# The route stage of an attention and expert kernel with fewer small VectorE instructions

## Chip, core and metric

The kernel runs on one core of a Trainium2 chip. The metric is the device time of one execution in microseconds (us).

## What is computed

The reference is one pre-norm transformer layer in fp32 on x of shape (4, 1024, 128): attention with 16 heads of width 8 and rotary positions, then a layer of 8 experts of which each token takes the one with the highest score.

```python
x = x + attention(layernorm(x), Wq, Wk, Wv, Wo)
xn = layernorm(x)
scores = einsum('bsh,he->bse', xn, wr) + br
expert_id = argmax(scores, axis=-1)                       # the first of equal ones
h = gelu(einsum('bsh,ehf->ebsf', xn, w1) + b1)            # 128 -> 512
y = einsum('ebsf,efh->ebsh', h, w2) + b2                  # 512 -> 128
out = x + y[expert_id]
```

## The kernel before

Four stages follow one another, each a block of programs for the five engines with a barrier behind it: the projection (`project_inputs`), the attention (`attend`), the route stage (`route`) and the expert stage (`expert_ffn`). The change lies in `route` and in the helper `row_norms`, which the projection also calls, once for each of the 4 batches with 8 tiles of 128 tokens.

The route stage takes 8 half batches of 512 tokens, 4 tiles (BT) of 128 each; k = 2b + h counts them. One half batch goes through these steps:

1. TensorE turns the raw heads (`turn_heads`, L973), VectorE divides by the softmax sums (`context`, L820 and L825), TensorE turns the result back (`transpose_context`, L980), ScalarE copies it (`copy_context`, L936), and TensorE multiplies by Wo (`times_wo`, L988).
2. VectorE adds the residual (`residual`, L835) and normalises the rows: statistics, variance plus epsilon, the square root on ScalarE (L941), the reciprocal (L173) and one Newton step in four small instructions (L175 to L181). A small copy writes the tokens' numbers beside the rows (L840); four instructions write the normalised rows (L842).
3. TensorE turns these (L995), ScalarE copies them (L945), TensorE forms the scores (`score_rows`, L1005).
4. VectorE chooses (`choose`): bias added (L854), highest score, equality, ties broken by a falling weight, one expert left (L856 to L864).
5. TensorE counts with triangular and full matrices of ones how many earlier tokens took the same expert (`rank_rows`, L1012 to L1015). The count so far of earlier half batches enters through `taken_bf`. VectorE adds the first place of each expert's region (L870), keeps the chosen one (L872), and reduces and casts it to the slot (L875, L880).
6. GpSimd sends the rows to their slots in memory by four indirect DMAs (L797).

The order on each queue is written by hand. TensorE does, for each half batch, `transpose_rows` and `score_rows` of the one before, `transpose_context` of this one, `rank_rows` of the one before, `times_wo` of this one and `turn_heads` of the next. VectorE does `context` of this one, `choose` of the one before and `residual` of this one. The first two half batches are written out; the others run in a loop over the batch on VectorE, ScalarE, GpSimd and SyncE, TensorE loops over b = 1, 2, and inside a loop an address or a waited value that depends on b comes from a register. A round below is the way from one residual add (L835) to the next.

At the start VectorE makes three constants (L810 to L812), for which TensorE waits. The raw heads of the first two half batches are waited for at the end of the attention. Behind the last half batch a product sums the tokens of each expert (L1043), VectorE works out from it the experts' padded regions (L906 to L930), and SyncE and ScalarE send filler rows behind each region (L766). The stage ends when these have landed.

## Time and profile before

| | us |
|---|---|
| median of 3 runs | 1014.37 |
| lowest and highest | 1011.82, 1016.59 |
| profiled execution | 1016.58 |
| its span in the profile | 1014.1 |
| TensorE busy in the span | 889.8 (88%) |
| VectorE busy | 773.2 (76%) |
| ScalarE busy | 635.8 (63%) |
| GpSimd busy | 153.3 (15%) |

The profile records one execution. The projection fills about the first 78 us, the attention goes on to about 792, the route stage to about 904, and the rest is the expert stage. PE is TensorE's multiplication and PEld its weight load, which overlap; DVE is VectorE, ACT ScalarE, POOL GpSimd, SP SyncE; a name with q behind it is the engine's queue (registers, branches, DMA issues). Idle time in brackets names the instruction whose end ended it. A row of the busy times by stretch names the stretch, its length, the busy time (and instructions) of PE, PEld, DVE, ACT and POOL, the mean granted clock, the DMA engines' share and the GB/s moved. The granted clock is given as a share of TensorE's 2.4 GHz; the lower of its two levels is 1.2 GHz.

### The profile page before, as it was taken

What the parts mean: (1) busy time and instruction counts of PE and PEld (TensorE: products, weight loads), DVE (VectorE), ACT (ScalarE), POOL (GpSimd) and SP (SyncE); (2) the same over time, 40 slices, a digit from 0 to 9 for tenths busy, and PEclk for the clock granted to TensorE, in tenths of its full rate; (3) what the DMA queues carried; (4) which work ended last, traced back from release to release, by engine and by line L of the source; (5) the groups of instructions that cost most, each with busy time, mean ns of one, the idle gap of its engine ahead of it and who ended that gap; (6) DMA issues with size and microseconds to landing.
All of it is one profiled execution on the core that took longest, in us unless ns stands there. A gap on an engine that the chain in (4) does not pass through costs nothing. (4 is left out here: it accounts for less than half of the span.)

```text
span 1014.1 us, 19752 instructions
## 1 busy us (share of the span) xinstructions
PE 889.8 (88%) x5265; PEld 304.7 (30%) x5266; DVE 773.2 (76%) x1134; ACT 635.8 (63%) x1212; POOL 153.3 (15%) x274
## 2 busy tenths in 40 slices
PE   4634799999999999999999999999998687629896
PEld 2310112222222222222222222222211576519875
DVE  6929779999999999999989999899960367635543
ACT  2230278888888888888888888888888211104332
POOL 4550000000000000000000000000000034314444
PEclk9775589999999999999999999999999666559999
DMA  4456131423414324143241332413331644136663
GB/s 114 177 156 192 49 106 31 120 75 86 123 51 112 85 74 129 50 106 90 69 137 49 100 96 64 137 51 98 105 91 73 204 128 138 46 108 198 185 181 99
DMA packets 61137, 108.61 MB, mean 107 GB/s; under 512 B 20026, under 2 KB 35773, under 8 KB 54992
## 3 DMA queue, kind: packets, MB, share of 16 engines
q1 hardware_dynamic: 57712, 101.37, 34.9%
q0 software_dynamic: 2816, 6.32, 1.7%
q10 hardware_dynamic: 576, 0.53, 0.2%
q8 instruction: 15, 0.25, 0.1%
q14 instruction: 18, 0.15, 0.1%
HBM read 82.86 MB, written 25.84 MB: 107 GB/s over the span
## 5 line engine op out<-in xcount | busy, mean ns | idle before, releaser
L540 DVE TENSOR_REDUCE neg_max<-m_ps 128x1 f32<-128x1024 f32 x512 | 601.5, 1218 | 66.0 <-PE m_ps L602 64.7
L576 ACT ACTIVATE probs<-s_ps 128x512 f32<-128x512 f32 x1024 | 554.0, 598 | 143.5 <-PE s_ps L621 138.6
L621 PE MATMUL s_ps<-exp_q,exp_k 75*128 75x512 bf16 x1024 | 313.8, 389 | 3.6 <-ACT probs L576 3.6
L632 PE MATMUL o_ps<-probs,v_sb 128*9 128x512 f32 x2048 | 271.0, 601 | 0.9 <-ACT probs L576 0.7
L602 PE MATMUL m_ps<-max_k,max_q 56*128 56x512 bf16 x1024 | 172.3, 401 | 30.6 <-DVE neg_max L540 16.4
L621 PEld LDWEIGHTS s_ps<-exp_q,exp_k 75*128 75x128 bf16 x1024 | 60.4, 97 | 295.2 <-ACT probs L576 289.7
L515 POOL TENSOR_TENSOR neg_pieces<-neg_t,zero_row 128x32 bf16<-128x32 f32 x32 | 8.0, 250 | 638.3 <-DVE neg_t L546 638.3
L602 PEld LDWEIGHTS m_ps<-max_k,max_q 56*128 56x128 bf16 x1024 | 48.6, 93 | 182.0 <-issue 115.3
L1167 DVE TENSOR_TENSOR pre<-h_ps,b_sb 128x512 f32<-128x512 f32 x40 | 27.6, 691 | 49.6 <-PE h_ps L1216 48.9
L632 PEld LDWEIGHTS o_ps<-probs,v_sb 128*9 128x9 f32 x2048 | 30.5, 88 | 107.6 <-ACT probs L576 88.8
L1216 PE MATMUL h_ps<-x_t,up 128*128 128x128 f32 x320 | 46.3, 290 | 7.8 <-DMA up<-w 7.0
L1194 ACT COPY x_t<-xt_ps 128x128 f32<-128x128 f32 x40 | 10.6, 265 | 62.3 <-PE xt_ps L1227 61.2
L1234 PE MATMUL y_ps<-w_sb,hid 128*128 x320 | 45.6, 286 | 0.8 <-DVE final L1181 0.7
L1216 PEld LDWEIGHTS h_ps<-x_t,up 128*128 128x128 f32 x320 | 40.4, 198 | 12.2 <-issue 10.3
L1150 POOL DMA_INDIRECT out<-final,row_in x40 | 39.9, 998 | 21.2 <-POOL gate_pool L1147 19.2
L1234 PEld LDWEIGHTS y_ps<-w_sb,hid 128*128 128x128 f32 x320 | 39.3, 193 | 4.1 <-issue 1.3
L379 PE MATMUL qk_ps<-xn_t,wqk_sb 128*128 128x512 f32 x32 | 24.9, 949 | 16.1 <-ACT xn_t L345 16.1
L1201 ACT ACTIVATE hid<-pre 128x512 f32<-128x512 f32 x40 | 25.2, 630 | 19.7 <-DVE pre L1167 19.7
L797 POOL DMA_INDIRECT sorted_rows<-rows,slot x32 | 31.2, 976 | 9.0 <-issue 8.1
L973 PE MATMUL ct_ps<-ident_sb,raw 128*128 128x128 f32 x128 | 27.2, 402 | 3.6 <-DVE taken_bf L812 3.6
L810 DVE CAST before_sb<-before_f 128x256 bf16<-128x256 f32 x1 | 0.3, 293 | 37.9 <-PEq L401 37.9
L353 ACT COPY v_stage<-v_ps 128x128 f32<-128x128 f32 x32 | 5.8, 307 | 35.9 <-PE v_ps L385 22.2
(114 smaller groups left out, 442.8 us busy)
## 6 DMA issues: line engine op xcount, KB each, us to landing
max_q<-q_parts SPq DMA_DIRECT2D x68, 192.0 KB
max_k<-k_parts SPq DMA_DIRECT2D x68, 192.0 KB
up<-w SPq DMA_DIRECT2D x40, 256.0 KB, 2.8
exp_q<-q_parts SPq DMA_DIRECT2D x48, 192.0 KB
exp_k<-k_parts SPq DMA_DIRECT2D x48, 192.0 KB
ctx_raw<-ctx_sb SPq DMA_DIRECT2D x32, 256.0 KB, 2.0
raw<-ctx_raw SPq DMA_DIRECT2D x8, 1024.0 KB, 5.8
row_in<-sorted_rows SPq DMA_DIRECT2D x40, 128.5 KB, 2.5
```

Of the source, the lines that this page charges most:

```text
L540: nc.vector.tensor_reduce(neg_max[:, hf, col:col + 1], m_ps[u % 2][:], mybir.AxisListType.XY, ALU.max, negate=True).then_inc(m_free, 1)
L576: nc.scalar.activation(probs[t % 2][:, j, :], s_ps[s_bank(par, n)][:], ACT.Exp, scale=QK_SCALE).then_inc(exp_done, 1)
L602: last = nc.tensor.matmul(m_ps[u % 2][:, kh, :], max_q[par][rows, j, qc * P:(qc + 1) * P], max_k[par][rows, j, kh * HALF:(kh + 1) * HALF], ...
L621: nc.tensor.matmul(s_ps[s_bank(par, n)][:], exp_k[par][0:SCORE_ROWS, j, kc * P:(kc + 1) * P], exp_q[par][0:SCORE_ROWS, j, hf * HALF:(hf + ...
L632: last = nc.tensor.matmul(o_ps[j * QUAD:j * QUAD + VW, :], v_sb[par][:, kc, j, :], probs[t % 2][:, j, :], start=(kc == 0), stop=(kc == TIL ...
L797: nc.gpsimd.indirect_dma_start(sorted_rows, bass.IndirectOffsetOnAxis(ap=slot[h][:, c:c + 1], axis=0), rows[h][:, c, :], None).then_inc(se ...
L973: last = nc.tensor.transpose(ct_ps[:, c * NG + g, :], raw[h][:, g, c * P:(c + 1) * P], ident_sb[:])
L1150: nc.gpsimd.indirect_dma_start(out, bass.IndirectOffsetOnAxis(ap=token, axis=0), final[p][:], None, bounds_check=B * S - 1, oob_is_err=Fal ...
L1167: nc.vector.tensor_tensor(pre[p % 2][:], h_ps[p % 2][:], b1_sb[:, bass.ds(e, 1), :].rearrange("p o c -> p (o c)").unsqueeze(2).to_broadcas ...
L1201: nc.scalar.activation(hid[p % 2][:], pre[p % 2][:], ACT.Gelu).then_inc(hid_ready, 1)
L1216: last = nc.tensor.matmul(h_ps[p % 2][:, f, :], up[p][:, f * P:(f + 1) * P], x_t[p][:], start=True, stop=True)
L1234: last = nc.tensor.matmul(y_ps[q % 2][:, 0:D], hid[q % 2][:, f, :], w2_sb[:, bass.ds(e, 1), f, :].rearrange("p o d -> p (o d)"), start=(f ...
```

## The change

- `row_norms`: the Newton step takes three instructions instead of four. Two of them are scalar_tensor_tensor (input op constant, then op second input).
- The token numbers are written once at the start of the stage, into eight row buffers instead of two, one for each half batch.
- The bias is added by a product in front of the scores: one row of ones (weights) times the bias row (moving), in fp32, into the same PSUM region. VectorE's bias add goes.
- The first place of each expert is added by a product too: a full matrix of ones times `plan_bf`, which holds the first places divided by 128 in bf16. VectorE's add goes.
- The running count is kept in bf16 only, so that its fp32 add and the cast are one instruction, which now stands behind the rank.
- The loops of the route stage on VectorE, ScalarE, GpSimd and TensorE are written out, so that addresses and waited values are constants. The wait for the sent rows ahead of the residual add goes; the one ahead of the slot's cast stays.

The diff, with context cut:

```diff
@@ -147,7 +147,7 @@
 
-NORM_STEPS = 7
+NORM_STEPS = 6
 
@@ -172,14 +172,12 @@
     dve.wait_ge(step, count + 3)
-    dve.tensor_tensor(tmp, rstd, rstd, ALU.mult).then_inc(step, 1)
+    dve.scalar_tensor_tensor(tmp, rstd, -0.5, rstd, ALU.mult, ALU.mult).then_inc(step, 1)
     dve.wait_ge(step, count + 4)
...
     dve.wait_ge(step, count + 5)
-    dve.tensor_scalar(tmp, tmp, -0.5, 1.5, ALU.mult, ALU.add).then_inc(step, 1)
+    dve.scalar_tensor_tensor(rstd, tmp, 1.5, rstd, ALU.add, ALU.mult).then_inc(step, 1)
     dve.wait_ge(step, count + 6)
-    dve.tensor_tensor(rstd, rstd, tmp, ALU.mult).then_inc(step, 1)
-    dve.wait_ge(step, count + 7)
 
@@ -694,16 +692,16 @@
         gate_pool = sb("gate_pool3", [P, 2])
-        rows = [sb(f"rows{p}", [P, BT, ROW]) for p in range(2)]
+        rows = [sb(f"rows{k}", [P, BT, ROW]) for k in range(2 * B)]
         xn_t = sb("xn_t3", [P, HALF])
...
         chosen = [sb(f"chosen{p}", [P, BT, E], BF16) for p in range(2)]
-        taken = sb("taken", [P, E])
+        slot_f = sb("slot_f", [P, BT])
+        plan_bf = sb("plan_bf", [P, E], BF16)
         taken_add = sb("taken_add", [P, E])
...
         place = sb("place", [P, BT, E])
-        slot_f = sb("slot_f", [P, BT])
         slot = [sb(f"slot{p}", [P, BT], U32) for p in range(2)]
@@ -752,10 +748,13 @@
         plan_step = sem("plan_step")
+        slot_step = sem("slot_step")
+        var_ready = sem("var_ready3")
+        sqrt_done = sem("sqrt_done3")
         block = ctx.enter_context(nc.Block())
...
         NB = 2 * B
-        ROUTE_STEPS = 8
+        ROUTE_STEPS = 5
         SENT = 16 * BT
@@ -795,11 +794,11 @@
                     nc.gpsimd.indirect_dma_start(sorted_rows, bass.IndirectOffsetOnAxis(ap=slot[h][:, c:c + 1], axis=0),
-                                                 rows[h][:, c, :], None).then_inc(sent[h], 16)
+                                                 rows[k][:, c, :], None).then_inc(sent[h], 16)
 
...
                 send(0, h)
-            with pool.Fori(1, B) as b:
+            for b in range(1, B):
                 for h in range(2):
@@ -808,9 +807,12 @@
             nc.vector.tensor_copy(before_sb[:], before_f[:]).then_inc(consts, 1)
-            nc.vector.memset(taken[:], 0.0).then_inc(consts, 1)
+            nc.vector.tensor_scalar(plan_bf[:], plan_sb[:, 0:E], 1.0 / P, None, ALU.mult).then_inc(consts, 1)
             nc.vector.memset(taken_bf[:], 0.0).then_inc(consts, 1)
-            dve.wait_ge(consts, 3)
+            for k in range(NB):
+                nc.vector.tensor_copy(rows[k][:, :, 2 * D:ROW].bitcast(U32),
+                                      tokens_sb[:, BT * k:BT * (k + 1)].unsqueeze(2)).then_inc(consts, 1)
+            dve.wait_ge(consts, 3 + NB)
 
@@ -829,21 +831,14 @@
                 dve.wait_ge(o_ready, k + 1)
-                if not (isinstance(b, int) and b == 0):
-
-                    dve.wait_ge(sent[h], SENT * b)
-                nc.vector.tensor_tensor(rows[h][:, :, D:2 * D], o_ps[:], x_all[:, bass.ds(2 * BT * b + BT * h, BT), :],
+                nc.vector.tensor_tensor(rows[k][:, :, D:2 * D], o_ps[:], x_all[:, BT * k:BT * (k + 1), :],
                                         ALU.add).then_inc(res_ready, 1)
...
                 row_norms(nc.vector, norm_step, k * (NORM_STEPS + 1) + 1, var_ready, sqrt_done, k,
-                          rows[h][:, :, D:2 * D], stats, mv, rstd[:, :], norm_tmp[:, :], gate[:, :])
-                nc.vector.tensor_copy(rows[h][:, :, 2 * D:ROW].bitcast(U32), tokens_of(b, h))
+                          rows[k][:, :, D:2 * D], stats, mv, rstd[:, :], norm_tmp[:, :], gate[:, :])
                 for c in range(BT):
-                    nc.vector.tensor_scalar(rows[h][:, c, 0:D], rows[h][:, c, D:2 * D], mv[:, c, 0:1], rstd[:, c:c + 1],
+                    nc.vector.tensor_scalar(rows[k][:, c, 0:D], rows[k][:, c, D:2 * D], mv[:, c, 0:1], rstd[:, c:c + 1],
                                             ALU.subtract, ALU.mult).then_inc(xn_ready, 1)
-
-            def tokens_of(b, h):
-                return tokens_sb[:, bass.ds(2 * BT * b + BT * h, BT)].unsqueeze(2)
 
@@ -851,30 +846,25 @@
                 dve.wait_ge(score_ready, k + 1)
-                nc.vector.tensor_tensor(score[:], score_ps, br_sb[:].unsqueeze(1).to_broadcast(wide), ALU.add).then_inc(route_step, 1)
+                nc.vector.tensor_reduce(best[:], score_ps, AX_X, ALU.max).then_inc(route_step, 1)
                 dve.wait_ge(route_step, s + 1)
+                nc.vector.tensor_tensor(score[:], score_ps, best[:].unsqueeze(2).to_broadcast(wide), ALU.is_equal).then_inc(route_step, 1)
+                dve.wait_ge(route_step, s + 2)
+                nc.vector.tensor_tensor(score[:], score[:], tie_sb[:].unsqueeze(1).to_broadcast(wide), ALU.mult).then_inc(route_step, 1)
+                dve.wait_ge(route_step, s + 3)
                 nc.vector.tensor_reduce(best[:], score[:], AX_X, ALU.max).then_inc(route_step, 1)
-                dve.wait_ge(route_step, s + 2)
-                nc.vector.tensor_tensor(score[:], score[:], best[:].unsqueeze(2).to_broadcast(wide), ALU.is_equal).then_inc(route_step, 1)
-                dve.wait_ge(route_step, s + 3)
-                nc.vector.tensor_tensor(score[:], score[:], tie_sb[:].unsqueeze(1).to_broadcast(wide), ALU.mult).then_inc(route_step, 1)
                 dve.wait_ge(route_step, s + 4)
-                nc.vector.tensor_reduce(best[:], score[:], AX_X, ALU.max).then_inc(route_step, 1)
-                dve.wait_ge(route_step, s + 5)
                 nc.vector.tensor_tensor(chosen[h][:], score[:], best[:].unsqueeze(2).to_broadcast(wide), ALU.is_equal).then_inc(chosen_ready, 1)
...
                 nc.vector.tensor_reduce(taken_add[:], chosen[h][:].rearrange("p c e -> p e c"), AX_X, ALU.add).then_inc(route_step, 1)
-                dve.wait_ge(route_step, s + 6)
-                nc.vector.tensor_tensor(taken[:], taken[:], taken_add[:], ALU.add).then_inc(route_step, 1)
                 dve.wait_ge(rank_ready, k + 1)
-                nc.vector.tensor_tensor(place[:], rank_ps, plan_sb[:, 0:E].unsqueeze(1).to_broadcast(wide), ALU.add).then_inc(route_step, 1)
-                dve.wait_ge(route_step, s + 8)
-                nc.vector.tensor_tensor(place[:], place[:], chosen[h][:], ALU.mult).then_inc(plan_step, 1)
-                dve.wait_ge(plan_step, 3 * k + 1)
-                nc.vector.tensor_copy(taken_bf[:], taken[:]).then_inc(plan_step, 1)
-                nc.vector.tensor_reduce(slot_f[:], place[:], AX_X, ALU.add).then_inc(plan_step, 1)
-                dve.wait_ge(plan_step, 3 * k + 3)
-                if not (isinstance(b, int) and b == 0):
+                nc.vector.tensor_tensor(place[:], rank_ps, chosen[h][:], ALU.mult).then_inc(plan_step, 1)
+                dve.wait_ge(route_step, s + 5)
+                nc.vector.tensor_tensor(taken_bf[:], taken_bf[:], taken_add[:], ALU.add).then_inc(plan_step, 1)
+                dve.wait_ge(plan_step, 2 * k + 2)
+                nc.vector.tensor_reduce(slot_f[:], place[:], AX_X, ALU.add).then_inc(slot_step, 1)
+                dve.wait_ge(slot_step, k + 1)
+                if b > 0:
 
@@ -884,7 +874,7 @@
             residual(0, 1)
-            with dve.Fori(1, B) as b:
+            for b in range(1, B):
                 context(b, 0)
@@ -894,7 +884,7 @@
 
-            p0 = 3 * NB
+            p0 = 2 * NB
             steps = [p0]
@@ -949,7 +939,7 @@
             square_root(0, 1)
-            with act.Fori(1, B) as b:
+            for b in range(1, B):
                 copy_rows(b - 1, 1)
@@ -992,7 +982,7 @@
                     pe.wait_ge(xn_ready, BT * k + c + 1)
-                    last = nc.tensor.transpose(n_ps[:, c * P:(c + 1) * P], rows[h][:, c, 0:D], ident_sb[:])
+                    last = nc.tensor.transpose(n_ps[:, c * P:(c + 1) * P], rows[k][:, c, 0:D], ident_sb[:])
                 last.then_inc(xn_tp, 1)
@@ -1001,8 +991,9 @@
                     pe.wait_ge(slot_ready, k)
+                nc.tensor.matmul(score_ps, before_f[0:1, 1, :], br_sb[0:1, :].unsqueeze(1).to_broadcast([1, BT, E]), start=True, stop=False)
                 for c in range(BT):
-                    last = nc.tensor.matmul(score_ps[:, c, :], xn_t[:, c * P:(c + 1) * P], wr_sb[:], start=True, stop=True)
+                    last = nc.tensor.matmul(score_ps[:, c, :], xn_t[:, c * P:(c + 1) * P], wr_sb[:], start=False, stop=(c == BT - 1))
                 last.then_inc(score_ready, 1)
@@ -1012,10 +1003,11 @@
                     nc.tensor.matmul(rank_ps[:, d:BT, :], before_sb[:, 1, :], chosen[h][:, 0:BT - d, :], start=False, stop=False)
+                nc.tensor.matmul(rank_ps, before_sb[:, 1, :], plan_bf[:].unsqueeze(1).to_broadcast([P, BT, E]), start=False, stop=False)
                 nc.tensor.matmul(rank_ps, before_sb[:, 1, :], taken_bf[:].unsqueeze(1).to_broadcast([P, BT, E]),
...
 
-            pe.wait_ge(consts, 3)
+            pe.wait_ge(consts, 3 + NB)
             def block_of(this, before, after):
@@ -1031,7 +1023,7 @@
             block_of((0, 1), (0, 0), (1, 0))
-            with pe.Fori(1, B - 1) as b:
+            for b in range(1, B - 1):
                 block_of((b, 0), (b - 1, 1), (b, 1))
```

## Rows read from the trace of the kernel before

**Rows 1.** Busy times by stretch, the route stage.

```profile
790.00:904.00 114.00, 72.54 (x361) 62.06 (x361) 66.94 (x323) 12.29 (x25) 32.85 (x41) 0.61 0.41 128
```

**Rows 2.** Time line, sixth round, looped: start, length (us), engine, line, operation [idle before].

```profile
857.36 0.69 DVE L835 TENSOR_TENSOR rows<-o_ps,x_all 128x512 f32<-128x512 f32 x1 [1.20 <-PE o_ps L988]
860.66 0.16 DVE L181 TENSOR_TENSOR rstd<-rstd,norm_tmp 128x4 f32<-128x4 f32 x1
860.96 0.38 DVE L840 COPY rows<-tokens_sb 128x4 uint32 x1
861.03 1.11 DVE L842 TENSOR_SCALAR rows<-rows,mv,rstd 128x128 f32<-128x128 f32 x4
...
863.20 1.77 PE L1005 MATMUL r_ps<-wr_sb,xn_t 128*128 128x8 f32 x8 [0.68 <-ACT xn_t L945]
865.00 0.19 DVE L854 TENSOR_TENSOR score<-r_ps,br_sb 128x32 f32<-128x32 f32 x1 [1.67 <-PE r_ps L1005]
...
865.95 0.59 ACT L936 COPY mixed_t<-a_ps 128x512 f32<-128x512 f32 x1 [2.80 <-PE a_ps L980]
866.37 0.21 PE L1012 MATMUL r_ps<-chosen,before_sb 128*128 128x32 bf16 x1 [0.46 <-DVE chosen L864]
866.59 2.08 PE L988 MATMUL o_ps<-wo_sb,mixed_t 128*128 128x128 f32 x8
868.92 0.69 DVE L835 TENSOR_TENSOR rows<-o_ps,x_all 128x512 f32<-128x512 f32 x1 [1.19 <-PE o_ps L988]
```

**Rows 3.** Time line, first round, unlooped, and the fifth's Wo product.

```profile
802.01 0.69 DVE L835 TENSOR_TENSOR rows<-o_ps,x_all 128x512 f32<-128x512 f32 x1 [3.96 <-PE o_ps L988]
...
805.32 0.16 DVE L181 TENSOR_TENSOR rstd<-rstd,norm_tmp 128x4 f32<-128x4 f32 x1
...
805.59 1.11 DVE L842 TENSOR_SCALAR rows<-rows,mv,rstd 128x128 f32<-128x128 f32 x4
807.76 1.06 PE L1005 MATMUL r_ps<-wr_sb,xn_t 128*128 128x8 f32 x8 [0.68 <-ACT xn_t L945]
...
810.40 2.08 PE L988 MATMUL o_ps<-wo_sb,mixed_t 128*128 128x128 f32 x8
812.51 0.69 DVE L835 TENSOR_TENSOR rows<-o_ps,x_all 128x512 f32<-128x512 f32 x1 [1.02 <-PE o_ps L988]
...
855.12 2.08 PE L988 MATMUL o_ps<-wo_sb,mixed_t 128*128 128x128 f32 x8
```

**Rows 4.** Time line, fourth round, ahead of its product with Wo.

```profile
843.07 0.58 ACT L936 COPY mixed_t<-a_ps 128x512 f32<-128x512 f32 x1 [1.66 <-PE a_ps L980]
...
843.93 0.21 PE L1012 MATMUL r_ps<-chosen,before_sb 128*128 128x32 bf16 x1 [0.90 <-DVE chosen L864]
...
844.09 2.05 PE L988 MATMUL o_ps<-wo_sb,mixed_t 128*128 128x128 f32 x8
```

**Rows 5.** Time line, start of the route stage.

```profile
792.58 0.29 DVE L810 CAST before_sb<-before_f 128x256 bf16<-128x256 f32 x1 [37.94 <-PEq L401]
...
792.98 3.68 PE L973 MATMUL ct_ps<-ident_sb,raw 128*128 128x128 f32 x16 [3.63 <-DVE taken_bf L812]
```

**Rows 6.** Groups of instructions: what, xcount | busy us, mean ns | idle.

```profile
L1005 PE MATMUL r_ps<-wr_sb,xn_t 128*128 128x8 f32 x64 | 12.2, 319 | 5.4 <-ACT xn_t L945 5.4
L1015 PEld LDWEIGHTS r_ps<-taken_bf,before_sb 128*128 128x128 bf16 x8 | 0.8, 104 | 0.0
L621 PEld LDWEIGHTS s_ps<-exp_q,exp_k 75*128 75x128 bf16 x1024 | 60.4, 97 | 295.2 <-ACT probs L576 289.7 <-issue 4.1
```

**Rows 7.** Time line, VectorE in the projection's last batch.

```profile
66.58 0.69 DVE L318 CAST qk_pieces<-qk_rot 128x1024 bf16<-128x1024 f32 x1 [5.04 <-DMA q_parts<-qk_pieces]
```

**Rows 8.** Time line, tail of the route stage.

```profile
890.28 0.19 DVE L870 TENSOR_TENSOR place<-r_ps,plan_sb 128x32 f32<-128x32 f32 x1
...
891.25 0.19 PE L1043 MATMUL r_ps<-taken_bf,before_sb 128*128 128x8 bf16 x1 [1.01 <-DVE slot L880]
```

**Rows 9.** Waits of SyncE's queue, stage's end: total us, times, longest.

```profile
SPq L676 <- DMA sorted_rows<-spare_sb: 4.7, 1, 4.7
```

More of the change, by code:

```diff
@@ L739, in route @@
         norm_step = sem("norm_step3")
-        var_ready = sem("var_ready3")
-        sqrt_done = sem("sqrt_done3")
         xn_ready = sem("xn_ready3")
```

## The prediction

> **What bounds the kernel now.** I first took the busy times by stretch to see how long the route stage is: 114.0 of the span's 1014.1 us, with TensorE at a mean clock share of 0.61 and VectorE busy 66.9 us [rows 1]. No engine is full there, so the stage is a chain of waits and busy shares tell nothing. Then I read the time line of one looped round, from one residual add (L835) to the next [rows 2]: VectorE adds the residual at 857.36, has the norm at 860.66, starts the normalised rows at 861.03; TensorE turns them, ScalarE copies, TensorE starts the scores at 863.20 (1.77 us), then turns the mixed heads, ScalarE copies them at 865.95, and TensorE starts the product with Wo at 866.59, which releases the next residual at 868.92. The round is 11.56 us. VectorE's choice of an expert starts at 865.00, beside the heads' transposes. VectorE then stands idle 1.19 us before the next residual [rows 2], so of the small instructions behind the score only those ahead of the rank product can matter to a round.
>
> Which of the two waits ends last before the Wo product? ScalarE's copy ends at 865.95 + 0.59 = 866.54, the Wo product starts 0.05 later; the rank products start at 866.37 and need about 0.2 us to issue [rows 2]. The copy decides there. In one round (the fourth) the transposes ran at the full clock and the copy ended at 843.07 + 0.58 = 843.65, while the rank products only started at 843.93 and Wo at 844.09 [rows 4]: there the choice decides.
>
> **The parts, one by one** (us; minus is gained).
>
> *One norm instruction fewer.* The four small instructions at L175 to L181 become three. They depend on one another, and the pitch of one (its length and the gap to the next) is 0.20: from L181 to the normalised rows it is 805.59 - 805.32 = 0.27 [rows 3], and the token copy between them takes 861.03 - 860.96 = 0.07 of it [rows 2]. (In the loop the copy follows L181 by 0.30, as it reads at a register's address.) On the path of all 8 half batches: 8 x -0.20 = -1.6. No scalar_tensor_tensor stands in the trace. From below I take it as no longer than the tensor_tensor of 0.16; from above, as 0.19 like the 32-element bias add at 865.00 [rows 2], which would cost 2 x 0.03 x 8 = +0.5. I take nothing more, as the operands have 4 elements.
>
> The same helper runs 4 times in the projection, with 8 columns for 4. There VectorE works through nearly without a gap until at the last batch it waits 5.04 us for a transfer of the pieces [rows 7]. The transfers start when the batches before them are ready, so most of the shift should come through: bounds 0 and -0.9; I take 3 x -0.2 = -0.6.
>
> *Token numbers written once.* In the unlooped half batch L181 to L842 is 805.59 - 805.32 = 0.27 [rows 3], in the looped one 861.03 - 860.66 = 0.37 [rows 2]; without the copy a pitch of 0.20 is left. So 2 x -0.07 and 6 x -0.17, together -1.15.
>
> *The price of it at the start.* TensorE waits for all constants. Now there are three instructions, from 792.58 to the first transpose at 792.98, 0.40 us [rows 5]. After the change there are eight token copies and one more scaling, less one clearing. Two small instructions that don't wait for each other start 0.07 to 0.08 apart (token copy 860.96, next 861.03 [rows 2]): (8 + 1) x 0.08 = +0.7. Nothing hides this: the raw heads are loaded before the stage begins. Bounds: 9 x 0.03 = +0.3 as if they came at the pace of the clearings that fit between the cast of 0.29 and TensorE's start, and 9 x 0.19 = +1.7 if each waits out the one before.
> The Trainium skill, "VectorE: DVE Perf Modes", section "The DRAIN you can't avoid", says that the next operation starts only when the pipe is empty; by that the nine would take their full length each, about +1.6 instead of +0.7. The pair above started 0.07 apart with 0.38 us of length, so the trace speaks against it here.
>
> *Loops written out.* In the loop the residual add reads x_all at a register's address. From the Wo product's start to the residual is 868.92 - 866.59 = 2.33 in the loop and 812.51 - 810.40 = 2.11 without one [rows 2, 3]; the round before that has 857.36 - 855.12 = 2.24 [rows 2, 3]. The six looped ones lie between these two, 0.13 to 0.22 above the unlooped: 6 x -0.165 = -1.0. The removed wait for the sent rows had long been met: those rows left two rounds, over 20 us, before. Nothing else of a looped round is longer than in the unlooped one: the product with Wo takes 2.08 in both [rows 2, 3]. More straight code brings more instruction fetches; the unlooped first rounds show no gap from them, so nothing. Bounds: -1.3 and 0.
>
> *The bias as a product.* This is the part that costs. It stands behind the wait for ScalarE's copy and ahead of the score products, so it lies wholly on the path: it delays the scores, the heads' transposes queued behind it on TensorE and with them the copy and Wo. One fp32 product is two load and multiply pairs (4 products, 8 entries). In the first round eight pairs take 1.06 [rows 3], the higher of the clock's two levels, 2.4 GHz, and in the looped one shown 1.77, nearly all of it the lower, 1.2 GHz [rows 2]; over all rounds 64 pairs take 12.2 us, 0.19 each [rows 6]. 8 rounds x 2 x 0.19 = +3.05; bounds 16 x 1.06/8 = +2.1 and 16 x 1.77/8 = +3.5.
> It has one row of weights instead of 128. Weight loads of bf16 take 97 ns with 75 rows (L621) and 104 with 128 (L1015) [rows 6], so few rows do not make it cheap.
> The Trainium skill, "TensorE: Matmul & The Clock Gate", section "LDWEIGHTS (loading the stationary operand)", says that the columns and not the rows set the time. By rows the term would be near zero and the whole change would give about -4.3; by columns it is the +3.05 above. The trace agrees with the columns.
>
> *The bias add gone from VectorE, first places in a product.* Scores come out of PSUM with the bias, so the chosen experts are ready one instruction of 0.19 [rows 2] and its gap sooner, 0.22. One more bf16 product for the rank costs some 0.05. In seven rounds the copy decides and nothing is gained; where the choice decides, as in the fourth, Wo starts 0.22 - 0.05 sooner, -0.17 (in the sum -0.2). What follows the rank (add of places, running count, cast) runs in VectorE's idle 1.19, so nothing in a round.
>
> *The tail.* Behind the last half batch this chain is alone. Bias add -0.22. From the first instruction after the rank (890.28) to the count product (891.25) it is 0.97 [rows 8]. After: the product with chosen and, 0.08 behind it, the running count, ready at 0.28; the reduction 0.21; the slot's cast 0.22: 0.71, so -0.26. One more rank product +0.05. Sum about -0.45. The stage's end follows: the filler rows go out once their places are known from the count, and SyncE waits 4.7 us for them to land [rows 9], which shifts as a whole.
>
> **Sum.** -1.6 - 0.6 - 1.15 + 0.7 - 1.0 + 3.05 - 0.2 - 0.45 = -1.25. The profiled execution took 1016.58 us (span 1014.1): it would be 1015.3. It is the slowest of those shown (median 1014.37, lowest 1011.82); the change against the median gives 1013.1 us. A difference under 0.5%, about 5 us, is what a measurement of this kernel cannot tell from no change.
>
> **Rivals.**
> A. *TensorE's clock falls better.* The first round, with fast scores, took 812.51 - 802.01 = 10.5 (residual to residual), the looped one shown, with slow ones, 11.56 [rows 2, 3], of which 0.3 is loop and token copy: 0.8 is the clock. The mean of 0.19 us a pair [rows 6] lies between these rounds' 0.13 and 0.22, so some five of eight rounds are slow. The change shortens VectorE's part ahead of the scores by 0.37, in which TensorE idles. If four rounds change sides, 4 x -0.8 = -3.2, and 4 x 2 x -0.1 for the bias pairs: -1.25 - 4.0 gives 1009.1. Against it: the mean clock share of 0.61 over the stage [rows 1] is near the lower level, so high stretches are short and a shift need not catch the scores. Chance 0.14.
> B. *The clock falls worse, and the bias product is the step that pays.* It puts two pairs between a rise of the clock and the scores. If the three fast rounds become slow, 3 x +0.8 and 16 pairs at 0.22 (+0.5) stand against -1.25: +1.65, 1016.0, slower than before. It decides from the second round that changes sides on. For it: where the scores were fast, in the first round, the product with Wo 2.6 us later was back at 2.08, as in the slow one [rows 2, 3]; a high level does not last a round. Against: the gap ahead of it gets shorter. Chance 0.20.
> C. *The change gains nothing on VectorE.* Start copies at full length (+1.0 more), fused instructions at 0.19 (+0.5), projection gain hidden behind its transfer (+0.6): +0.85, 1015.2. For it: a transfer does end last in the projection. Chance 0.13.
> D. *The one-row product is nearly free.* Total -4.3, 1010.1. Only the pairs of the trace speak against it, and these are clear. Chance 0.03.
>
> **How the numbers follow.** Forecast 0.50 with its own range 1011 to 1015.5. All cases but the far ends of A and B stay within 5 us of 1014.4; what is left is the spread of the runs, 1011.8 to 1016.6. Faster by over 0.5%: most of A's lower half and a little of D and of the forecast's tail, 0.13. Slower by over 0.5%: B's tail, 0.05. Range 1009 to 1016.6.
>
> **What would show it.** Right: first transpose 0.7 later after the stage's start; the last norm instruction to the normalised rows 0.20 everywhere; Wo to residual 2.11 in all rounds; ten pairs ahead of the score's reader, 1.3 or 2.2 long, and rank products that start before the copy ends by 0.3 or more; count product 0.97 after the rank becomes 0.7. Wrong: rounds all of one clock level (A, B), a bias product of under 0.1 (D), start copies at their full length (C), or gaps named "issue" in the written-out rounds. The forecast is wrong if the route stage changes by more than 2 us in either direction at the same clock levels.

## The result

| us | before | after |
|---|---|---|
| median of 22 runs each | 1012.65 | 1007.24 |
| lowest and highest | 1009.95, 1017.12 | 1004.23, 1014.47 |
| span of the profiled execution | 1014.1 | 1005.5 |
| projection, up to the attention's start | 78.28 | 77.53 |
| attention, unchanged code | 714.30 | 710.85 |
| route stage | 111.59 | 108.04 |
| the 7 rounds between the 8 residual adds | 78.65 | 75.17 |

The change makes the kernel faster: the ratio is 0.995 with a 95% interval of 0.9935 to 0.9964, or 5.4 us by the medians. The forecast was -1.25 us, 1013.1, and its range ended at 1009.0. So it was wrong. Of the distance to 1007.24, 1.7 us are the kernel before, whose median over 22 runs lies so much under that of the three shown (1014.37).

The terms that were counted can be read in the time line of the changed kernel. First the start of the stage (start, length, engine, line, operation, idle before), to set beside [rows 5]:

```profile
788.38 0.29 DVE L809 CAST before_sb<-before_f 128x256 bf16<-128x256 f32 x1 [37.94 <-PEq L399]
788.59 0.17 DVE L810 TENSOR_SCALAR plan_bf<-plan_sb 128x8 bf16<-128x8 f32 x1
788.67 0.16 DVE L813 COPY rows<-tokens_sb 128x4 uint32<-128x4 uint32 x1
788.70 0.06 DVE L811 MEMSET taken_bf<- 128x4 uint32 x1
788.74 0.59 DVE L813 COPY rows<-tokens_sb 128x4 uint32<-128x4 uint32 x7
...
789.39 3.68 PE L963 MATMUL ct_ps<-ident_sb,raw 128*128 128x128 f32 x16 [4.25 <-DVE rows L813]
```

The seven token copies behind the first take 0.59 us together; TensorE starts 1.01 after the stage's first instruction, against 0.40. Now one round, the fourth, to set beside [rows 2, 3]:

```profile
830.51 0.69 DVE L834 TENSOR_TENSOR rows<-o_ps,x_all 128x512 f32<-128x512 f32 x1 [1.20 <-PE o_ps L978]
...
833.01 0.18 DVE L173 RECIPROCAL rstd<-norm_tmp 128x4 f32<-128x4 f32 x1 [0.27 <-ACT norm_tmp L931]
833.22 0.16 DVE L175 SCALAR_TENSOR_TENSOR norm_tmp<-rstd 128x4 f32<-128x4 f32 x1
833.41 0.16 DVE L177 TENSOR_TENSOR norm_tmp<-norm_tmp,mv 128x4 f32<-128x4 f32 x1
...
833.61 0.16 DVE L179 SCALAR_TENSOR_TENSOR rstd<-norm_tmp,rstd 128x4 f32<-128x4 f32 x1
833.81 1.11 DVE L840 TENSOR_SCALAR rows<-rows,mv,rstd 128x128 f32<-128x128 f32 x4
...
835.98 0.40 PE L994 MATMUL r_ps<-br_sb,before_f 1*128 1x32 f32 x2 [0.68 <-ACT xn_t L935]
...
836.32 1.06 PE L996 MATMUL r_ps<-wr_sb,xn_t 128*128 128x8 f32 x8
...
837.41 0.19 DVE L849 TENSOR_REDUCE best<-r_ps 128x4 f32<-128x32 f32 x1 [1.30 <-PE r_ps L996]
...
838.00 0.58 ACT L926 COPY mixed_t<-a_ps 128x512 f32<-128x512 f32 x1 [2.07 <-PE a_ps L970]
...
838.56 0.21 PE L1003 MATMUL r_ps<-chosen,before_sb 128*128 128x32 bf16 x1 [0.60 <-DVE chosen L857]
...
838.75 2.05 PE L978 MATMUL o_ps<-wo_sb,mixed_t 128*128 128x128 f32 x8
...
840.84 0.69 DVE L834 TENSOR_TENSOR rows<-o_ps,x_all 128x512 f32<-128x512 f32 x1 [1.20 <-PE o_ps L978]
```

The round takes 10.33. From the reciprocal to the normalised rows it is 0.80, Wo to residual 2.09, and the bias product delays the scores by 0.34. The scores take 1.06, which is the clock's higher level. Here are those of rounds one to three, five and six, and of the last half batch (TensorE's rows of the time line):

```profile
803.05 1.50 PE L996 MATMUL r_ps<-wr_sb,xn_t 128*128 128x8 f32 x8
...
814.36 1.88 PE L996 MATMUL r_ps<-wr_sb,xn_t 128*128 128x8 f32 x8
...
826.00 1.06 PE L996 MATMUL r_ps<-wr_sb,xn_t 128*128 128x8 f32 x8
...
846.66 1.06 PE L996 MATMUL r_ps<-wr_sb,xn_t 128*128 128x8 f32 x8
...
857.00 1.06 PE L996 MATMUL r_ps<-wr_sb,xn_t 128*128 128x8 f32 x8
...
878.80 1.88 PE L996 MATMUL r_ps<-wr_sb,xn_t 128*128 128x8 f32 x8
```

With the fourth (above) and the seventh (1.15 at 867.52), five of the seven rounds have their scores at or near the high level; the kernel before has three (1.06, 1.06, 1.18), and 1.52 to 1.88 in the others. This is where the forecast missed.

The granted clock, set beside the starts of the scores, shows how a round comes by its level. Here are three stretches of the kernel before and three of the changed one (columns as in [rows 1], the clock third from the end). Each goes nearly from one change of the clock to the next:

```profile
825.90:829.10 3.20, 1.64 (x11) 0.99 (x8) 2.62 (x15) 0.20 (x1) 1.84 (x2) 1.00 0.59 151
829.30:839.40 10.10, 8.53 (x41) 7.72 (x41) 6.10 (x33) 1.32 (x3) 3.83 (x5) 0.50 0.37 129
839.60:842.80 3.20, 2.41 (x16) 1.87 (x16) 2.16 (x8) 0.58 (x1) 0.02 (x1) 1.00 0.80 189
```

```profile
854.80:858.00 3.20, 2.40 (x15) 1.85 (x16) 1.97 (x6) 0.58 (x1) 0.38 (x1) 1.00 0.15 49
858.20:864.80 6.60, 6.21 (x34) 5.58 (x32) 4.35 (x26) 0.79 (x2) 3.33 (x5) 0.50 0.11 40
865.00:868.20 3.20, 1.94 (x13) 1.47 (x13) 2.28 (x6) 0.58 (x1) 0.52 (x1) 1.00 0.17 62
```

| us | clock falls at | scores start at |
|---|---|---|
| before, rounds 1 to 7 | 808.7, 819.0, 829.2, 842.9, 853.1, 863.4, 873.6 | 807.76, 818.56, 829.88, 841.47, 852.32, 863.20, 874.92 |
| after, rounds 3 to 7 | 827.4, 837.6, 847.9, 858.1, 868.3 | 826.00, 836.32, 846.66, 857.00, 867.52 |

The falls of these rows lie 10.2 or 10.3 apart, but for one gap of 13.7 before. In the kernel before the scores start every 10.8 to 11.7, so each time later against the fall: 0.9 ahead of it (1.06 long), 0.4 ahead (1.52), 0.7 behind it (1.88), and after the long gap 1.4, 0.8 and 0.2 ahead and 1.3 behind (1.06, 1.18, 1.77, 1.87). In the changed kernel they start every 10.3 to 10.5, 1.4 ahead of the fall in the third round and still 0.8 ahead in the seventh. During the low stretches TensorE does the Wo product and turns the next raw heads, and the clock rises again within that work or up to 0.7 us behind it. Ahead of a fall it has done the rows' transposes and, in the fast rounds, the scores. What makes the clock rise and fall where it does was not tried.

Last, the tail, to set beside [rows 8], and the busy times by stretch (columns as in [rows 1]):

```profile
882.24 0.19 DVE L861 TENSOR_TENSOR place<-r_ps,chosen 128x32 f32<-128x32 f32 x1 [0.19 <-PE r_ps L1007]
...
882.98 0.19 PE L1035 MATMUL r_ps<-taken_bf,before_sb 128*128 128x8 bf16 x1 [0.78 <-DVE slot L870]
```

```profile
790.00:904.00 114.00, 75.89 (x395) 64.14 (x394) 61.18 (x281) 13.17 (x28) 32.87 (x41) 0.62 0.43 133
```

The mean granted clock of the stretch is 0.62 against 0.61 in [rows 1]. The mean hides what changed: which products get the high level.

### The profile page after: what moved, and what is told of

It is laid out like the page before. It is cut to its first block and busy times, and to the rows that moved or that the text cites. A ratio compares the mean times of both kernels' runs of the same rounds, so it can differ in the third digit from the quotient of the medians.

```text
span 1005.5 us, 19586 instructions
## 1 busy us (share of the span) xinstructions
PE 884.8 (88%) x5289; PEld 304.4 (30%) x5290; DVE 767.7 (76%) x1098; ACT 635.8 (63%) x1212; POOL 153.3 (15%) x274
## 5 line engine op out<-in xcount | busy, mean ns | idle before, releaser
L630 PEld LDWEIGHTS o_ps<-probs,v_sb 128*9 128x9 f32 x2048 | 30.5, 88 | 106.8 <-ACT probs L574 89.7
L377 PE MATMUL qk_ps<-xn_t,wqk_sb 128*128 128x512 f32 x32 | 22.3, 862 | 17.6 <-ACT xn_t L343 17.6
L963 PEld LDWEIGHTS ct_ps<-ident_sb,raw 128*128 128x128 f32 x128 | 26.8, 226 | 5.2 <-DVE rows L813 5.2
```

What stands on the lines that cost most here:

```text
L630: last = nc.tensor.matmul(o_ps[j * QUAD:j * QUAD + VW, :], v_sb[par][:, kc, j, :], probs[t % 2][:, j, :], start=(kc == 0), stop=(kc == TIL ...
L963: last = nc.tensor.transpose(ct_ps[:, c * NG + g, :], raw[h][:, g, c * P:(c + 1) * P], ident_sb[:])
```

## Where the profile pair's time went

The seven rounds, summed, from before to after:

| part of a round | before | after | difference | forecast for seven |
|---|---|---|---|---|
| reciprocal to normalised rows (norm, token copy) | 8.38 | 5.67 | -2.71 | -2.4 |
| Wo product to residual add | 15.80 | 14.76 | -1.04 | -1.0 |
| bias product, start to the scores' start | 0 | 2.57 | +2.57 | +2.7 |
| scores' start to the choice's start | 10.59 | 9.02 | -1.57 | 0 |
| choice's start to Wo product | 10.99 | 10.17 | -0.82 | -0.2 |
| rest | | | +0.09 | 0 |
| sum | 78.65 | 75.17 | -3.48 | -0.9 |

The first three rows are the instructions that the change touches. The fourth has the same eight products on both sides, so it is the clock. The fifth needs both: in four rounds instead of one the transposes of the mixed heads are fast and the copy is early, so that the shorter choice can pay, and these rounds take 1.33, 1.34, 1.33 and 1.43 where the others take 1.52 to 1.59 (the one such round of before took 1.52, as its choice was longer).

## The experiments

**Two controls, and two parts alone.** e1 is the kernel before, e2 the changed one, both unchanged.

> The kernel before, profiled once more. Theory C (clock): route stage (start of its first cast to the first clearing of the expert stage, 111.6 us in the profile before) within 1.5 us of that, with three or fewer of the seven full rounds showing scores of about 1.06 us; rounds split into 10.5 to 11.0 and 11.5 to 11.8 by that alone. Theory N (the attention really got shorter by the norm's new form): attention, 714.3 us in the profile before and 710.8 after, comes out at 714 again. Theory R (the attention's 3.5 us is spread between executions): anything from 710 to 716.

> The changed kernel, profiled once more. C: again four or more of the seven rounds with scores of about 1.06 us and a route stage of 107.5 to 109; rival S (the written-out code itself is faster than counted, whatever the clock): the same stage length even if the fast rounds are fewer. N: attention 711 again; R: anything from 710 to 716. Time against before about 0.995.

e3 is the kernel before with only the loops of the route stage written out:

```diff
-            with dve.Fori(1, B) as b:
+            for b in range(1, B):
```

(likewise on ScalarE, GpSimd and TensorE, with x_all and the token numbers at constant places)

> The kernel before with the route stage's loops written out and nothing else. By the terms of the forecast: 6 x -0.165 for the residual's address and 6 x -0.10 for the token copy's, -1.6 us. S: -3 us or more at the same clock levels. C: the route stage moves by -1.6 plus 0.8 for each round that changes its clock level, readable from the length of the scores (1.06 or 1.88). N: attention unchanged at 714.

e4 is the changed kernel with the bias added by VectorE again:

```diff
-  nc.tensor.matmul(score_ps, before_f[0:1, 1, :], br_sb[0:1, :]..., start=True, stop=False)
+  nc.vector.tensor_tensor(score[:], score_ps, br_sb[:]..., ALU.add).then_inc(route_step, 1)
```

> The changed kernel with the bias added by VectorE again (product gone, one more instruction ahead of the choice, all else as changed). By the terms: the product took 0.33 us of each round with a fast clock and 0.56 with a slow one, so -2.6 to -3.0 us in eight rounds; +0.22 in the tail; where the choice then decides over the copy, in rounds with fast transposes, +0.3 each: in all -1.5 to -2.5 against the changed kernel. C: if the shorter rounds lose the high clock at the scores, each such round costs 0.8 and the kernel is no faster than the changed one, 0.994 to 0.996 of before. Rival (the product itself keeps the clock up): fewer fast rounds than with it and 0.996 or more.

| | ratio, 95% | route stage | 7 rounds | attention |
|---|---|---|---|---|
| e1 | 1.0007, 0.9993 to 1.0021 | 112.74 | 79.51 | 711.04 |
| e2 | 0.9959, 0.9947 to 0.9972 | 106.81 | 74.68 | 711.01 |
| e3 | 0.9973, 0.9961 to 0.9984 | 108.24 | 75.04 | 708.40 |
| e4 | 0.9935, 0.9922 to 0.9949 | 106.25 | 73.06 | 708.48 |

Each group of runs is compared with its own runs of the kernel before, on its own chip. The attention's code is the same in all kernels, and over the 14 profiles it took 708.4 to 714.3; the two kernels with the old norm in this table took 711.04 and 708.40, the two with the new one 711.01 and 708.48. So the 3.45 us that the first pair of profiles shows there are spread, and not the change. The route stage is another matter: 111.6 and 112.7 in the two profiles of before, 108.0 and 106.8 in the two of after, 4.7 less on average, and the projection 0.7 less. Together 5.4, as much as the medians differ. e1 has scores near the high level in one of its seven rounds (1.06, and 1.26 next to it), e2 in five; e2's stage is a little shorter than the 107.5 to 109 expected. Theory N, a shorter attention by the new norm, falls with e1 and e3.

e4 beats e2 by 0.0024 of 1012.7, 2.4 us, plus or minus 1.9. That fits what was forecast for the bias product (+3.05, less the 0.4 or so that the shorter choice returns) but does not measure it closely. e3 was to give the terms for the loops, about -1.6; it gives -2.7 by its ratio, plus or minus 1.2, which is just not told apart from them. Its rounds show where more could come from:

```profile
824.58 1.06 PE L1005 MATMUL r_ps<-wr_sb,xn_t 128*128 128x8 f32 x8 [0.68 <-ACT xn_t L945]
...
835.04 1.06 PE L1005 MATMUL r_ps<-wr_sb,xn_t 128*128 128x8 f32 x8 [0.67 <-ACT xn_t L945]
...
845.50 1.06 PE L1005 MATMUL r_ps<-wr_sb,xn_t 128*128 128x8 f32 x8 [0.68 <-ACT xn_t L945]
...
855.97 1.06 PE L1005 MATMUL r_ps<-wr_sb,xn_t 128*128 128x8 f32 x8 [0.68 <-ACT xn_t L945]
```

Four rounds of 10.46 in a row have fast scores. Against a fast round of before (10.77) they are 0.31 shorter, 0.21 from the Wo product to the residual and 0.10 from the reciprocal to the rows, and both are the loops' terms; what is left of e3's gain is rounds that changed level. This profile is of the fastest of e3's 11 executions (1006.68, the median is 1009.65), so it may show more of them than usual.

**Rounds made longer.** If longer rounds lose the high level more often, added length must cost more than itself. e5 is e3 with two small dependent copies in each half batch ahead of the token copy; e10 is the changed kernel with three. The edit of e5:

```diff
+  for n in range(2):
+      nc.vector.tensor_copy(extra[n][:], rstd[:] if n == 0 else extra[0][:]).then_inc(extra_step, 1)
+      dve.wait_ge(extra_step, 2 * k + n + 1)
```

> The written-out loops alone, and in each half batch two dependent copies of 4 elements more in front of the token copy: 2 x 0.20 on the path of each round, +3.2 us against the loops written out alone (which stood at 0.9973 of before, seven full rounds 75.0 us, of which four at 10.46). C (it is the round's length that decides whether the scores meet the high clock): rounds of 10.87 do not hold the fast scores as those of 10.46 did; at least two more rounds have scores of 1.5 to 1.9 us and cost 0.8 each, seven rounds take 79 to 81 us, the kernel 1.000 to 1.003 of before. S (written-out code is fast by itself): four or more rounds stay at 10.87, the sum is 75.04 + 2.8 = 77.8, the kernel 1.0005 or less.

> The changed kernel with three dependent copies of 4 elements more ahead of the normalised rows: 3 x 0.20 on the path of each of eight half batches, +4.8 us by the terms, so 1.000 of before (from 0.9955). C: rounds of 10.93 no longer hold the fast scores; against four or five fast rounds of the changed kernel two to three are left, each lost one costs 0.8 for scores and 0.2 for the bias product: +2 to +3 more, 1.002 to 1.003. S: no more than the 4.8.

| us | e3 to e5 | changed kernel to e10 |
|---|---|---|
| median | 1009.65 to 1017.62 | 1007.24 to 1018.82 |
| 7 rounds | 75.04 to 82.80, +7.8 | 75.17 to 85.35, +10.2 |
| of these, the copies themselves | +3.8 | +4.4 |
| scores' start to choice's start | 8.97 to 12.34, +3.4 | 9.02 to 12.40, +3.4 |
| scores at or near the high level | 5 of 7, to 1 | 5 of 7, to 1 |

The ratios are 1.0028 (1.001 to 1.0045) and 1.0063 (1.0042 to 1.0084): both are now slower than the kernel before. By the ratios e10 is 11.4 us above the changed kernel, plus or minus 2.6, where its copies account for about 5.0 in eight half batches. That is more than the theory C expected too (1.002 to 1.003). e5 is 5.6 above e3, plus or minus 2.1, where its copies account for about 4.4: by the times alone that is no more than the copies, and its 3.4 rests on the two profiles, one of them the fast one above. The scores of e5 from the second round:

```profile
817.04 1.88 PE L1010 MATMUL r_ps<-wr_sb,xn_t 128*128 128x8 f32 x8 [0.68 <-ACT xn_t L950]
...
829.05 1.88 PE L1010 MATMUL r_ps<-wr_sb,xn_t 128*128 128x8 f32 x8 [0.68 <-ACT xn_t L950]
...
841.20 1.88 PE L1010 MATMUL r_ps<-wr_sb,xn_t 128*128 128x8 f32 x8 [0.68 <-ACT xn_t L950]
...
853.22 1.88 PE L1010 MATMUL r_ps<-wr_sb,xn_t 128*128 128x8 f32 x8 [0.68 <-ACT xn_t L950]
```

Nothing of TensorE's own work was touched in either, and in the profiles each lost 3.4 us in the same eight products. The theory by which the added copies cost only their own length falls with e10; e5 agrees in its profile. The copies of e5 were longer than expected (last section).

**Other parts alone.** e7 is the kernel before with only the new `row_norms`. e9 is the changed kernel with the token copy back in each half batch and none at the start. e6 is the changed kernel with the bias product moved ahead of the wait for ScalarE's copy:

```diff
-                pe.wait_ge(xn_copied, k + 1)
                 nc.tensor.matmul(score_ps, before_f[0:1, 1, :], br_sb[0:1, :]..., start=True, stop=False)
+                pe.wait_ge(xn_copied, k + 1)
```

> The kernel before with the Newton step in three instructions and nothing else. By the terms 8 x -0.20 in the route stage and -0.7 ahead of the attention, -2.3 us, 0.9977. C: the rounds at the fast level are then 10.57 and the scores stay fast in more of them than in the kernel before (3 of 7): up to -0.8 for each, 0.996. N: the attention itself gets shorter by 3; rival of C: rounds spread as before, 0.9977.

> The changed kernel with the token numbers copied inside each half batch again, at constant addresses. By the terms: the first transpose of the stage comes 0.6 us sooner (1.01 to 0.40 after the first cast), each round is 0.07 longer (10.40 where it was 10.33), 8 x 0.07 = +0.55: nothing in the time, 0.995 to 0.996. C: rounds of 10.40 still hold the fast scores.

> The changed kernel with the bias product put ahead of TensorE's wait for ScalarE's copy of the rows, behind the wait for the slot. The product then runs in the 0.68 us in which TensorE idles there: 0.33 us less per round with a fast clock and up to 0.56 with a slow one, -2.6 to -3.0 in eight rounds, as far as the choice does not decide over the copy ahead of Wo, which it does not with fast transposes either by more than 0.1: rounds of 10.0, time 0.993 of before. C: rounds of 10.0 keep the fast scores from the third on, as those of 10.2 did. Rival: at 10.0 the scores drift out of the high clock again on the other side, some rounds at 10.9, and the kernel is no faster than with the bias on VectorE (0.9935).

| | ratio, 95% | 7 rounds | scores' lengths in them |
|---|---|---|---|
| e7 | 0.9972, 0.9953 to 0.9991 | 75.36 | 1.06 1.06 1.23 1.69 1.88 1.06 1.06 |
| e9 | 0.9969, 0.9952 to 0.9987 | 78.14 | 1.06 1.07 1.67 1.88 1.25 1.88 1.06 |
| e6 | 0.9917, 0.9892 to 0.9941 | 73.43 | 1.20 1.45 1.88 1.06 1.06 1.06 1.88 |

e7 gives 2.8 us, plus or minus 1.9, where the terms say 2.3: not told apart from them. e9 was a miss. Its first round took 10.40 with scores of 1.06, and the expectation was that rounds of such a length keep the fast scores. It kept them for two rounds, then took 11.49 and 11.93 with scores of 1.67 and 1.88. The granted clock shows the slip: it fell at 803.1, 813.3, 823.6 and 833.8, 10.2 or 10.3 apart, while the scores started at 801.82, 812.42, 823.31 and 835.04. So the length of one round does not set its level; what does is where its scores start against the fall, and that adds up over the rounds before. Of the 3.0 us that e9's seven rounds take more than the changed kernel's, the scores' row makes 1.1, the token copies 0.5 and another small VectorE instruction 0.8 (last section). What the token copies cost by themselves is not resolved: e9's interval overlaps those of the changed kernel (0.9935 to 0.9964) and of e2. e6 hides the bias product behind ScalarE's copy: 0.9917 against 0.9959 for e2, other chips, about what e4 gains. The time is near the expected one, the rounds are not: fast scores from the third round on were expected, and only the fourth to sixth have them. Those rounds take 10.21, 9.92 and 9.67, and then the clock falls at 864.3, 6.8 after the fall before, and the seventh's scores start at 864.42 and take 1.88. Rounds can be too short to keep in step as well, as the rival said.

**The waits filled.** e8 is e6 with useless products of bf16 in TensorE's waits, e11 has four instead of two of them ahead of the rows' transposes, e12 is e4 with such products (two, two, one):

```diff
+                for _ in range(2):       # 4 in e11
+                    nc.tensor.matmul(n_ps[:, 0:2 * P], before_sb[:, 1, :], before_sb[:]..., start=True, stop=True)
                 for c in range(BT):
                     pe.wait_ge(xn_ready, BT * k + c + 1)
```

(and one ahead of the scores and of the rank)

> The kernel with the early bias product, and products of bf16 ones without use (256 columns, weights of 128) in TensorE's waits: two ahead of the rows' transposes, one ahead of the scores, one ahead of the rank, each about 0.2 to 0.3 us at 1.2 GHz. If the clock follows how busy TensorE is, the stage's mean clock rises from 0.62 and the product with Wo falls from 2.08 toward 1.1 us in some rounds: 2 to 6 us less than without them. Rival: the waits are too short a part of the round to change it, Wo stays at 2.08, and the products delay what stands behind them by 0.1 to 0.2 a round: 0.5 to 1.5 us more than without them.

> The kernel with the early bias product and fills, with four instead of two useless products ahead of the rows' transposes (0.4 us more at 1.2 GHz, in a wait of which 0.5 to 1.3 us were left). If the fills carry the clock: mean clock share from 795 to 880 above 0.72, more rounds near 9.2 as the second one was, 0.985 to 0.988. Rival: rounds spread as with two, 0.989 to 0.991, or the transposes start late and it is 0.991 or more.

> The bias on VectorE, with useless products in TensorE's waits: two ahead of the rows' transposes, two ahead of the scores, one ahead of the rank. Without them this kernel was at 0.9935 with rounds of 10.2. If the fills carry the clock as with the early bias product (0.9893 against 0.9917 without): 0.989 to 0.991. Rival: the choice, later by 0.22 with the bias on VectorE, sets Wo in every round with fast transposes, and nothing is gained: 0.993.

| | ratio, 95% | median | 7 rounds | scores at or near high |
|---|---|---|---|---|
| e8 | 0.9893, 0.9867 to 0.9918 | 1003.17 | 72.34 | 4 of 7 |
| e11 | 0.9891, 0.9869 to 0.9912 | 1002.44 | 70.80 | 6 of 7 |
| e12 | 0.9919, 0.9893 to 0.9945 | 1003.62 | 71.47 | 7 of 7 |

e12 is the cleanest picture of a stage that stays in step. All seven rounds take 10.20 to 10.22, and all seven scores 1.06; the transposes of the mixed heads behind them even get a little shorter, where in the changed kernel they grow. Those of e12 in the second, fourth and sixth round, and then those of the changed kernel in its third to sixth:

```profile
814.05 0.74 PE L972 MATMUL a_ps<-ident_sb,mixed 128*128 128x128 f32 x4
...
834.47 0.69 PE L972 MATMUL a_ps<-ident_sb,mixed 128*128 128x128 f32 x4
...
854.89 0.63 PE L972 MATMUL a_ps<-ident_sb,mixed 128*128 128x128 f32 x4
```

```profile
826.91 0.66 PE L970 MATMUL a_ps<-ident_sb,mixed 128*128 128x128 f32 x4
...
837.23 0.73 PE L970 MATMUL a_ps<-ident_sb,mixed 128*128 128x128 f32 x4
...
847.57 0.83 PE L970 MATMUL a_ps<-ident_sb,mixed 128*128 128x128 f32 x4
...
857.92 0.94 PE L970 MATMUL a_ps<-ident_sb,mixed 128*128 128x128 f32 x4
```

From 0.66 to 0.94 and then 1.09 (at 868.52): in rounds of 10.33 to 10.45, with falls 10.2 or 10.3 apart, the fall moves forward through these four transposes by about 0.1 a round, until it reaches the scores (1.15 in the seventh). In rounds of 10.21 the falls of e12 (804.2, 814.4, 824.7, 834.9, 845.2, 855.4, 865.6) stay behind them. e2, the same program as the changed kernel, has rounds of 10.32 and 10.33 and transposes of 0.63 throughout, as its falls (838.1, 848.3, 858.6, 868.8) come later against the scores: there too the transposes' end comes nearer to the fall each round (837.86, 848.18, 858.51, 868.84), but it reaches it only in the last. So two executions of one program can differ in how many rounds are fast. Fast scores make a round shorter by 0.8, and a round near the distance of the falls keeps the scores fast; longer rounds lose them (before, e5, e9, e10), and so do the two short ones of e6. This is the shape of the gain as the profiles show it, one execution each.

e8 and e11 are the fastest versions, some 1.1% under the kernel before and 4 to 6 us under the changed one. Whether the filling does it is not settled: the intervals of e8 and e11 overlap that of e6, which has no filling, and e12, with seven fast scores out of seven, is no faster than e8. The mean granted clock from 795 to 880 does not settle it either: 0.65 in the changed kernel and 0.73 in e2, without filling, 0.70 in e6, 0.72 in e8, 0.75 in e11, and 0.67 in e12. The Wo product fell to 1.14 in one round of e8 and one of e11, rounds of 9.17 and 9.25, and took 1.82 to 2.08 in the others. e11 was expected at 0.985 to 0.988 if the fills carried the clock and came out where its rival put it; e12's ratio lies between its two theories.

## Why the prediction was wrong

- **The step that failed** is one that has no term: the sum took the clock's levels in each round as they were. Their change was rival A, at 0.14. In the profile pair it made about -3.3: -1.6 in the scores' row, some -0.6 of the row behind it, and another -1.2 in the first half batch. A's own price was -4.0, for four rounds that change sides. The first half batch took 8.86 to its residual instead of 9.43 although its first transpose comes 0.6 later, its transposes of the mixed heads at 0.66 instead of 1.12 and its Wo product at 1.36 instead of 2.08. That part comes and goes: the first half batch took 8.67 in e2 and 10.05 in e4. On average over the two profiles of each kernel the route stage got 4.7 shorter where the terms for it sum to -0.65.
- **Why A was priced too low.** The prediction argued that "the mean clock share of 0.61 over the stage [rows 1] is near the lower level, so high stretches are short and a shift need not catch the scores." The mean said nothing: 0.62 after. The high stretches are short, but the clock rises and falls once in most rounds, at distances close to a round's length. What should have been read is the list of the eight scores before, 1.06, 1.52, 1.88, 1.06, 1.18, 1.77, 1.87, 1.88. It climbs, falls back and climbs again. That is a fall of the clock which moves through the rounds, with the scores at its edge, as the falls set beside the scores show; then whatever changes a round's length has a second effect, which can be large. One looped round and one unlooped one were compared instead. By the Trainium skill, "TensorE: Matmul & The Clock Gate", section "Loop structure matters more than you think", it is the loop nest that decides whether matmuls stay warm. The traces agree in so far as the same eight products take 1.06 or 1.88, with only VectorE's part of the nest changed (e3 and e5).
- **Rival B**, the bias product between a rise of the clock and the scores, did not come: e2 has five scores at 1.06 with the product there, e4 five without it, in one profile each.
- **Choice (-0.2)** was mis-sized: -0.82 in the rounds. "In seven rounds the copy decides" holds only while the transposes of the mixed heads run slow; in the round shown above the copy ends at 838.58, and Wo starts at 838.75, behind the rank products, which start at 838.56 and not 0.3 ahead of the copy's end.
- **Norm and token copy**: right. 0.80 or 0.81 from the reciprocal to the normalised rows, once 0.85, against 1.08 in the first round, 1.31 in the second, which is not looped, and 1.17 to 1.26 in the looped ones; a scalar_tensor_tensor of 4 elements takes 162 ns, no longer than a tensor_tensor. In the projection -0.75, forecast -0.6; by the means over all 14 profiles it is -0.6.
- **Start copies (+0.7)**: right, +0.6, and the seven copies start about 0.07 apart.
- **Loops (-1.0)**: right, -1.04; 2.09 to 2.12 in all rounds. No gap from instruction fetches shows in the written-out rounds.
- **Bias product (+3.05 for eight)**: right in kind and size, 0.33 to 0.34 at the high level, 0.56 at the low one, +2.57 for seven. Groups of instructions of the route stage after, beside [rows 6]:

```profile
L996 PEld LDWEIGHTS r_ps<-wr_sb,xn_t 128*128 128x128 f32 x64 | 9.9, 236 | 0.4
...
L994 PE MATMUL r_ps<-br_sb,before_f 1*128 1x32 f32 x16 | 3.7, 313 | 5.4 <-ACT xn_t L935 5.4
...
L994 PEld LDWEIGHTS r_ps<-br_sb,before_f 1*128 1x128 f32 x16 | 2.7, 213 | 7.0 <-ACT xn_t L935 7.0
```

  A load of one row takes 213 ns and one of 128 rows 236, so D falls.
- **Tail**: from the first instruction behind the rank to the count product 0.74 (882.24 to 882.98), was 0.97; forecast 0.71. It can't be seen in the stage's end: from the start of VectorE's last instruction to the next stage it is 6.52 before and 7.04 after. SyncE's wait for the filler rows makes 0.2 of that (4.9 against the 4.7 of [rows 9]); the rest stays open.

## What to carry to other kernels

Where a stage repeats with a period of some us and the clock rises and falls once in it, list the same product's length over all periods before any sum, and its start beside the falls of the granted clock: if it drifts, a few tenths more or less per period can be worth twice themselves. Expect the result to vary between executions of one program, as in e2 and the changed kernel. In such a stage price added work on the path with this second effect too, even a 4-element copy. Compare the counted terms with segments of the time line and never with the difference of one pair of spans: of the 8.6 us between these two spans, 3.45 were spread in code that was not touched.

## What was not expected of the hardware

- In five of the eight half batches the second extra copy of e5 is 0.40 or 0.41 long, and the one ahead of it 0.17, though both have 4 elements. VectorE's rows of one round:

```profile
850.32 0.17 DVE L843 COPY extra<-rstd 128x4 f32<-128x4 f32 x1
850.52 0.41 DVE L843 COPY extra<-extra 128x4 f32<-128x4 f32 x1
850.97 0.17 DVE L845 COPY rows<-tokens_sb 128x4 uint32<-128x4 uint32 x1
```

  The long copies start 0.52 or 0.53 behind the start of one of GpSimd's sends (here 850.00); in the seventh half batch the same copy starts 0.49 behind one (873.20) and takes 0.17. The same is seen of the instruction that adds epsilon to the variance (L170), ahead of the square root: in the third round of the changed kernel it takes 0.38 at 822.03, 0.55 behind a send at 821.48, and the round is 0.2 longer for it. e9 has this in five of its seven rounds. In the second half batch of the kernel before it is a TENSOR_SCALAR of the Newton step (0.39 at 815.68), which fits the 1.31 of that round. In the route stage of all 14 profiles the copies and TENSOR_SCALARs of 4 elements that start 0.52 to 0.57 behind a send take 0.37 to 0.41. A scalar_tensor_tensor does not: 0.16 at 823.28, 0.54 behind a send. No run moved or removed a send, so the cause stays open.
- The last half batch's scores take 1.87 or 1.88 in all 14 profiles, e12 too. They are the only ones ahead of which TensorE turns no next raw heads: in the changed kernel it stands idle 3.94 us between the Wo product and the rows' transposes at 876.32.
- Fp32 transposes run at the higher level too: four take 0.63 to 0.66 or 1.09.
